# First expert stage: the down step one expert behind, routing and norms dealt out anew, paced sends, sorted rows in two loads, gathered rows in attention's output slots

## The chip, the cores and the metric

The kernel runs on one core of a Trainium2 chip. The metric is the device time of one execution in microseconds; before the change it is 783.23 us, the median of three runs (780.76 to 787.34).

## The reference, cut to what matters

x is 4 x 512 tokens of width 128. Four residual blocks follow one another, each behind a layer norm:

```
x = x + SSM(norm(x))          # a linear scan over time, 64 complex states, an output product with W_out
x = x + MoE(norm(x))          # 8 experts, hidden 256, the best 2 of each token, gates from sigmoids
x = x + Attention(norm(x))    # 16 heads of 64, relative position bias, softmax over 512 keys, no mask
x = x + MoE(norm(x))          # the same weights as above

# MoE, per token t:
logits = t @ router_w.T;  top 2;  g = sigmoid(top) / (sum + 1e-10)
out    = sum over the 2 experts of  g_e * ((silu(t @ w_gate[e]) * (t @ w_up[e])) @ w_down[e])
```

Everything is float32. The kernel multiplies in a faster format of TensorE (fp32r) and keeps the accuracy by splitting operands in a high and a low part: "three" is the group of three matmuls hi x hi, lo x hi, hi x lo.

## The kernel before, in words

**Units.** The 2048 tokens are 16 tiles of 128, or 4 chunks of 512 (one chunk is one batch element). Every engine has its order of work written out by hand (the `@block` functions at the end of the file), and semaphores tie them together; there is no planner.

**State-space part** (to about 47 us). VectorE (DVE) computes the states of each chunk with four operations (lines 2112 to 2121), TensorE (PE) the outputs (`ssm_out`, line 1859).

**First expert stage** (about 47 to 202 us), in two ways at once:
- Chunk 0 is done *dense*: every expert over all 512 tokens. For each expert `dense_gate_up` (12 matmuls of 512 columns, two halves), `dense_silu` on ScalarE (ACT), `dense_products` on DVE (line 500), `dense_down` on PE (16 small matmuls, line 481), `dense_add` on DVE (line 508). Hidden values lie in two buffers, so the product of expert e waits for the down step of expert e-2; `dense_gate_up(e)` waits for the products of expert e-1.
- Meanwhile chunks 1 to 3 are *routed*. Group 0 is chunk 1, group 1 is chunks 2 and 3. DVE does the routing in small operations (`group_shared`, `group_sum`, `group_max`, `group_index`, `group_mask`, `group_start`, `group_slots`, `group_blocks`, `group_weights`), PE the logits and the counting (`group_logits`, `group_count`). GpSimd (POOL) then sends the normalised rows to slots sorted by expert in DRAM, one indirect DMA of 128 rows for each tile and choice (`scatter_rows`, line 691; 8 for group 0, 16 for group 1). SyncE's queue (SP) waits for all sends of a group and loads the sorted rows back with one DMA (`load_sorted`, line 1772).
- The sorted rows are *blocks* of 128 rows of one expert each, 15 of group 0 and 23 of group 1, in quads of four. `blocks_first` runs one block after another: gate and up (line 301 to 303), a turn of the hidden values (line 768), down (line 801). A quad is turned by `sorted_turn` (line 721); the first quad of group 1 is turned behind block 12. The expert of a block comes from `group_blocks`, read into a PE register (`block_expert`; line 667 writes it).
- POOL's sends are spread over PE's progress by waits (`third_of_step`, then one per block).

**Attention** (about 202 to 675 us). Steps n = 0 to 127, 32 for each batch element, r is the step in its element. PE does scores (line 1113), turns of probabilities (1128), the product with v (1146) and one *job* per step (`job`): projections, values, output projections, and turns of normalised chunks (`ln_turn`, line 374). DVE adds the bias and finds the maximum (line 1309), and among other things does the norms ahead of attention in small pieces (`layer_norms`) and adds the gathered expert outputs to x (`combine`, line 962). POOL normalises probabilities (line 1711) and, in the first 16 steps, gathers the expert outputs of group 1 (`gather_rows`, line 698). SP loads the bias bands of the 16 heads in five parts (`load_band`, line 1768); before a head's first use DVE waits for its part (`BAND_WAIT`). The gathered rows of group 1 lie where the last three heads' bands belong, so the fifth part waits for all 24 combines.

**Second expert stage** (about 675 us to the end): the same blocks in three groups; its code is touched where `load_sorted`, `sorted_turn` and `block_spread` are.

## Time and profile before

| | us |
|---|---|
| median of three runs | 783.23 |
| the profiled execution | 783.74 |
| span of its profile (first to last instruction) | 781.9 |
| PE busy | 710.0 (91%) |
| DVE busy | 550.9 (70%) |
| ACT busy | 451.8 (58%) |
| POOL busy | 310.2 (40%) |
| TensorE's mean granted clock, 1 is full | 0.964 |

How to read it: all times are microseconds from the first instruction of the span. A PE that counts as busy may run at half clock: the granted clock is 1.0 at 2.4 GHz and 0.5 at 1.2 GHz. An instruction's row shows when it started, how long it took, and in brackets how long its engine had stood idle and what ended that.

### The profile page before, as it was taken

The numbers are of one execution on the slowest core, as the hardware profiler recorded it, in microseconds if no ns is written. First come the engines' busy times: TensorE is split into PE (matmuls) and PEld (weight loads), VectorE is DVE, ScalarE is ACT, GpSimd is POOL, SyncE is SP. The second block draws the span as 40 slices with busy tenths as digits, with TensorE's granted clock in tenths as the row PEclk, the third lists the DMA queues.
The fourth block names the chain that finished last, engine by engine and source line by source line (L and its number), as shares of the span: only waits on it lengthen the run. The fifth ranks groups of instructions, "written<-read, shape, count | busy, mean of one in ns | idle before, by whom it ended". The sixth has DMA issues, their size and how long they took to land.

```text
span 781.9 us, 14138 instructions
## 1 busy us (share of the span) xinstructions
PE 710.0 (91%) x4316; PEld 495.2 (63%) x4316; DVE 550.9 (70%) x1723; ACT 451.8 (58%) x1096; POOL 310.2 (40%) x391
## 2 busy tenths in 40 slices
PE   4985969489889897999999999999999999998998
PEld 2673857377656555666566667566666666587786
DVE  7965346245689866776976676976698978477476
ACT  5445203245567754775775776676756677555454
POOL 1071315111277522343433443343335676613452
PEclk9978889799999998999999999999999999999999
DMA  9900023412610011000000000006000332031522
GB/s 243 249 0 5 14 64 132 122 43 64 219 42 21 11 32 41 1 1 1 1 1 1 1 2 1 1 1 180 1 1 11 111 93 82 18 89 49 137 75 58
DMA packets 51527, 43.37 MB, mean 55 GB/s; under 512 B 3216, under 2 KB 45840, under 8 KB 51456
## 3 DMA queue, kind: packets, MB, share of 16 engines
q1 hardware_dynamic: 48128, 35.63, 16.1%
q0 software_dynamic: 3328, 6.83, 2.9%
q8 instruction: 39, 0.64, 0.3%
q14 instruction: 32, 0.26, 0.1%
HBM read 26.70 MB, written 15.75 MB: 54 GB/s over the span
## 4 chain that ended last, share of the span: by engine, by line
PE 70%; DVE 17%; issue 6%; ACT 4%; another core or an unknown queue 1%; DMA 1%; POOL 0%; SPq 0%; DVEq 0%; ACTq 0%; POOLq 0%
PE psum L1146 13%; PE psum L1113 10%; PE psum L1128 9%; PE psum L301 8%; PE psum L303 6%; PE psum L302 6%; PE psum L801 5%; DVE prob L1309 4%; PE psum L1070 4%; PE psum L768 3%; PE psum L481 2%; DVE probT L1316 1%; PE psum L721 1%; DVE qkT_lo L1323 1%; ACT prob L1568 1%
## 5 line engine op out<-in xcount | busy, mean ns | idle before, releaser
L1711 POOL TENSOR_SCALAR prob<-prob,ones 128x512 f32<-128x512 f32 x256 | 175.4, 698 | 266.4 <-DVE ones L1295 265.9
L1568 ACT ACTIVATE prob<-prob,ones 128x512 f32<-128x512 f32 x256 | 183.8, 720 | 138.2 <-DVE ones L1309 138.2
L1309 DVE CUSTOM_DVE_ANT_0 prob<-psum,bias_band 128x512 f32<-128x512 f32 x256 | 161.5, 687 | 65.1 <-PE psum L1113 57.8
L1128 PE MATMUL psum<-ident,prob 128*128 128x128 f32 x1024 | 125.8, 274 | 6.8 <-DVE ones L1309 6.4
L1128 PEld LDWEIGHTS psum<-ident,prob 128*128 128x128 f32 x1024 | 115.2, 141 | 18.3 <-issue 10.0
L1146 PE MATMUL psum<-probT,v 128*64 128x512 f32 x512 | 126.3, 615 | 0.0
L1316 DVE COPY probT<-psum 128x512 f32<-128x512 f32 x128 | 82.2, 678 | 8.1 <-PE psum L1128 8.1
L1574 ACT COPY probT<-psum 128x512 f32<-128x512 f32 x128 | 74.1, 579 | 1.0 <-PE psum L1128 0.2
L817 DVE TENSOR_TENSOR hid_s<-silu_s,psum 128x256 f32<-128x256 f32 x91 | 37.6, 418 | 43.0 <-ACT silu_s L810 32.6
L1146 PEld LDWEIGHTS psum<-probT,v 128*64 128x64 f32 x512 | 31.5, 138 | 56.8 <-issue 55.8
L810 ACT ACTIVATE silu_s<-psum 128x256 f32<-128x256 f32 x91 | 35.1, 387 | 55.4 <-PE psum L303 48.4
L801 PE MATMUL psum<-ws_down,hT 128*128 x364 | 58.8, 285 | 1.6 <-issue 0.9
L1113 PEld LDWEIGHTS psum<-qkT_hi 64*128 64x128 f32 x256 | 24.0, 183 | 54.7 <-issue 50.0
L1113 PE MATMUL psum<-qkT_hi 64*128 64x512 f32 x256 | 57.3, 444 | 0.9 <-ACT v L1583 0.6
L801 PEld LDWEIGHTS psum<-ws_down,hT 128*128 128x128 f32 x364 | 49.0, 195 | 4.6 <-issue 3.4
L1113 PE MATMUL psum<-qkT_lo,qkT_hi 64*128 64x512 f32 x256 | 50.5, 391 | 0.0
L1113 PE MATMUL psum<-qkT_hi,qkT_lo 64*128 64x512 f32 x256 | 50.3, 389 | 0.0
L1323 DVE TENSOR_TENSOR qkT_lo<-psum,qkT_hi 128x512 fp32r<-128x512 f32 x64 | 44.0, 687 | 7.7 <-ACT qkT_hi L1563 7.0
L1568 ACT ACTIVATION_READ_ACCUMULATOR prob<-prob,ones 128x1 f32 x256 | 48.5, 189 | 0.0
L712 POOL TENSOR_TENSOR ws_lo<-ws_raw,ws_hi 128x512 fp32r<-128x512 f32 x16 | 22.6, 1422 | 56.1 <-DVE ln_shift L347 28.3
L301 PE MATMUL psum<-ws_hi,sortedT_hi 128*128 x91 | 43.3, 476 | 0.6 <-issue 0.6
L768 PE MATMUL psum<-ident,hid_s 128*128 128x128 f32 x182 | 36.3, 282 | 3.4 <-DVE ones L667 2.5
(306 smaller groups left out, 1282.8 us busy)
## 6 DMA issues: line engine op xcount, KB each, us to landing
bias_band<-bias_rows SPq DMA_DIRECT2D x16, 448.0 KB, 4.9
ys<-y SPq DMA_DIRECT2D x16, 256.0 KB, 4.9
ws_down<-in_w_down SPq DMA_DIRECT2D x4, 512.0 KB, 10.3
sorted<-xs SPq DMA_DIRECT2D x2, 960.0 KB, 6.2
ws_raw<-in_w_gate SPq DMA_DIRECT2D x2, 768.0 KB, 6.8
ws_raw<-in_w_up SPq DMA_DIRECT2D x2, 768.0 KB, 8.6
xs<-zero SPq DMA_DIRECT2D x1, 1472.0 KB, 10.5
xs<-x_norm SPq DMA_DIRECT2D x1, 1472.0 KB, 6.8
```

The source lines that it names most:

```text
L301: nc.tensor.matmul(dst, lh, rh, start=start, stop=False)
L768: last = nc.tensor.transpose(bank[HT_BANK + i % 2][:, h * P:(h + 1) * P], s_hid[stage_of(i)][:, i % 4, h * P:(h + 1) * P], ident[:, :])
L801: last = nc.tensor.matmul(bank[y_home(i)][:, j * P:(j + 1) * P], hT[stage_of(i)][:, i % 3, h * P:(h + 1) * P], ws_down[stage_of(i)][:, bas ...
L1113: last = nc.tensor.matmul(bank[scores_home(n) + h][:, :], lq[rows, 0, q], rk[rows, 1, :], start=(i == 0), stop=(i == 2))
L1128: last = nc.tensor.transpose(bank[turned_home(n) + h][:, j * P:(j + 1) * P], prob[:, n % PROBS, h, j * P:(j + 1) * P], ident[:, :])
L1146: last = nc.tensor.matmul(bank[PV_BANK][h * DK:(h + 1) * DK, :], v[:, kt, col], probT[:, u % 2, h, kt, :], start=(kt == 0), stop=(kt == QT ...
L1309: nc.vector.tensor_tensor_reduce(out=prob[:, buf, h, :], in0=bank[scores_home(n) + h][:, :], in1=row_bias, scale=-1.0, scalar=NEG_START, o ...
L1316: nc.vector.tensor_copy(probT[:, u % 2, 1, :, qt * P:(qt + 1) * P], bank[turned_home(n) + 1][:, :].rearrange("p (k q) -> p k q", k=QT)).th ...
L1323: nc.vector.tensor_tensor(qkl[u % 2][:, i, :], bank[home][:, :], qkh[u % 2][:, i, :].bitcast(F32), ALU.subtract).then_inc(a_pl, 1)
L1568: nc.scalar.activation(prob[:, buf, h, :], prob[:, buf, h, :], ACT.Exp, bias=peak[:, buf, h:h + 1], scale=-1.0, accum_out=total[:, buf, h: ...
L1574: nc.scalar.copy(probT[:, u % 2, 0, :, qt * P:(qt + 1) * P], bank[turned_home(n)][:, :].rearrange("p (k q) -> p k q", k=QT)).then_inc(a_ea, 1)
L1711: nc.gpsimd.tensor_scalar(prob[:, buf, h, :], prob[:, buf, h, :], inv[:, buf, h:h + 1], 1.0, ALU.mult, ALU.mult).then_inc(a_n, 1)
```

## The change: what it does

1. **PE's order in the dense part.** The down step of expert e now follows the gate and up step of expert e+1 (before: of e+2). Turns, counts and logits of the routed chunks are placed anew between them.
2. **The bias rows** (four small matmuls, two copies by ACT) move from behind expert 1 to ahead of the last `ssm_out`, into banks 2 and 3; the second half of expert 0 waits for the copies.
3. **DVE's and ACT's orders** in the dense part: routing of group 0 and of group 1 earlier, the low part of a chunk and the sums later; ACT loads the table for silu right behind the exponentials (`dense_table`).
4. **POOL** starts its splitting of weights only when the last states are done (before: when the first norms were).
5. **Sends:** those of group 0 wait one third of a step longer in terms of PE's progress; those of group 1 are released two blocks earlier (block i-4 in place of i-2), two of them by the last down steps.
6. **`load_sorted`** (all five groups): two DMAs, the first four blocks and then the rest, with a semaphore each.
7. **`group_blocks(1)`** runs at block 12 instead of 14.
8. **Attention:** the gathered rows of group 1 go to `R(18)`, which is four of the five slots of attention's output `oT`; they are gathered choice by choice, with a semaphore for each part of four tiles; one combine per step in steps 8 to 23 instead of two per step in eight steps; the copies into slots 1 to 4 wait for the combines that empty them; the fifth part of the bands no longer waits. Chunk 1 is normalised in steps 3 to 9, chunks 2 and 3 together in the second batch element, and their turns move to (0, 18), (1, 18) and (2, 2).

The diff, cut to its core:

```diff
@@ -160,7 +160,7 @@
-             enumerate((R(84), IN_BAND(48), R(0), R(8)))]
+             enumerate((R(84), R(18), R(0), R(8)))]
@@ -462,6 +464,8 @@
         for half in range(2):
+            if e == 0 and half == 1:
+                pe.wait_ge(s_ev, 6)
@@ -473,7 +477,7 @@
             pe.wait_ge(GS["wd0"], 32)
-            pe.wait_ge(s_ev, 6)
+            pe.wait_ge(m_x, 4)
@@ -556,7 +560,11 @@
-        dve.wait_ge(GS["lg"], 1 + STAGE.index(stage))
+        if stage == 0:
+            dve.wait_ge(m_o, CH - 1)
+            dve.wait_ge(ld_late, 32)
+        else:
+            dve.wait_ge(GS["lg"], 1 + STAGE.index(1))
@@ -694,7 +709,7 @@
-        landed = GS["gd"][STAGE[g]][tile // QT]
+        landed = GS["gc"][2 * r + n // QT] if g == 1 else GS["gd"][STAGE[g]][tile // QT]
@@ -714,7 +729,7 @@
-        pe.wait_ge(GS["ld"][g], 16)
+        pe.wait_ge(GS["ld" if b == 0 else "ld2"][g], 16)
@@ -922,6 +937,11 @@
+
+    def dense_table(act):
+
+        act.wait_ge(ld_late, 32)
+        nc.scalar.activation(GRP[0]["spare"], iota8[:, 0:1], ACT.Silu)
@@ -1007,8 +1027,8 @@
             return "p", b, 0, r - 26
-        if (b, r) in ((0, 14), (0, 19), (1, 18)):
-            return "t", 2, 1 + ((0, 14), (0, 19), (1, 18)).index((b, r))
+        if (b, r) in ((0, 18), (1, 18), (2, 2)):
+            return "t", 2, 1 + ((0, 18), (1, 18), (2, 2)).index((b, r))
@@ -1353,30 +1373,40 @@
...
+            if b > 0:
+                norm_in_steps(3, b - 1, b, r - 12)
+                if r == 1:
+                    group_weights_start(dve, 1)
+                if r == 2:
+                    group_weights_end(dve, 1)
+                norm_in_steps(2, 1, 2, r - 3)
+                if 8 <= r < 8 + 4 * QT:
+                    part, n = (r - 8) // QT, (r - 8) % QT
+                    if n == 0:
+                        dve.wait_ge(GS["gc"][part], 16 * QT)
+                    dve.wait_ge(GS["cb"], c_done[0])
+                    combine(dve, 1, part // 2, part % 2 * QT + n)
+            if b == 1:
+                norm_in_steps(2, 2, 4, r - 2)
+
+        def norm_in_steps(k, c0, c1, at):
+            steps = QT * (c1 - c0) // 2
+            if at == 0:
+                if k == 2:
+                    dve.wait_ge(GS["cb"], 2 * QT * (c1 - 1))
+                ln_stats(dve, k, c0, c0 + 1)
+            if at == 1:
+                if c1 > c0 + 1:
+                    ln_stats(dve, k, c0 + 1, c1)
+                ln_moments(dve, k, c0, c1)
+            if at == 2:
+                ln_start(dve, k, c0, c1)
+                ln_newton(dve, k, c0, c1)
+            if at in (3, 4):
+                ln_newton(dve, k, c0, c1)
+            if 5 <= at < 5 + steps:
+                ln_norm(dve, k, c0 * QT + 2 * (at - 5), c0 * QT + 2 * (at - 5) + 2)
@@ -1428,7 +1458,7 @@
                 ln_low(dve, 2, 0, XT_BANK)
-            if i == 14:
+            if i == 12:
@@ -1576,6 +1606,8 @@
             act.wait_ge(a_pv, QT * u + QT)
+            if 1 <= u <= 4:
+                act.wait_ge(GS["cb"], 2 * QT + QT * u)
@@ -1691,13 +1723,15 @@
         for i in range(2 * QT):
-            third_of_step(3 * 4 + i)
+            third_of_step(3 * 4 + 1 + i)
                 third_of_step(3 * 7 + i)
+            elif i < 5:
+                pool.wait_ge(DN["dn"], i + 4)
             else:
-                pool.wait_ge(GS["gu"], i - 2)
+                pool.wait_ge(GS["gu"], i - 4)
@@ -1711,7 +1745,7 @@
-                gather_rows(pool, 1, n // 2, n % 2)
+                gather_rows(pool, 1, n % (2 * QT), n // (2 * QT))
@@ -1769,7 +1803,9 @@
-            sp.dma_start(xs_in[g][:, :, :], xs_dram[g].rearrange("(b p) d -> p b d", p=P)).then_inc(GS["ld"][g], 16)
+            of_block = xs_dram[g].rearrange("(b p) d -> p b d", p=P)
+            sp.dma_start(xs_in[g][:, 0:4, :], of_block[:, 0:4, :]).then_inc(GS["ld"][g], 16)
+            sp.dma_start(xs_in[g][:, 4:, :], of_block[:, 4:, :]).then_inc(GS["ld2"][g], 16)
@@ -1787,7 +1823,6 @@
         load_band(3)
-        sp.wait_ge(GS["cb"], 3 * 2 * QT)
@@ -1909,6 +1944,8 @@
         ln_turn(pe, 1, 1, 5)
+        pe.wait_ge(m_z, 3 * (CH - 1) + 1)
+        bias_rows()
@@ -1917,26 +1954,25 @@
         group_logits(pe, 0, 5)
         dense_gate_up(pe, 0)
         dense_gate_up(pe, 1)
-        pe.wait_ge(m_x, 4)
-        bias_rows()
+        dense_down(pe, 0)
+        dense_gate_up(pe, 2)
+        dense_down(pe, 1)
         pe.wait_ge(DN["rt"], 1)
         ln_turn(pe, 1, 2, 4)
-        dense_gate_up(pe, 2)
-        dense_down(pe, 0)
+        dense_gate_up(pe, 3)
         pe.wait_ge(LN[1]["lo"], 3)
-        ln_turn(pe, 1, 3, 4)
-        dense_gate_up(pe, 3)
-        dense_down(pe, 1)
-        group_count(pe, 0, 5)
+        group_count(pe, 0, 4)
+        pe.wait_ge(GS["rs"], 1)
+        ln_turn(pe, 1, 3, 5)
+        dense_down(pe, 2)
         dense_gate_up(pe, 4)
-        dense_down(pe, 2)
-        group_logits(pe, 1, 4)
+        group_logits(pe, 1, 5)
+        dense_down(pe, 3)
         dense_gate_up(pe, 5)
-        dense_down(pe, 3)
+        dense_down(pe, 4)
+        dense_gate_up(pe, 6)
         pe.wait_ge(GS["pb"], 1)
-        dense_gate_up(pe, 6)
-        dense_down(pe, 4)
-        group_count(pe, 1, 5)
+        group_count(pe, 1, 4)
         dense_down(pe, 5)
         blocks_first()
         enter()
@@ -1994,22 +2030,23 @@
         ln_apply(act, 1, 1, 0)
         ln_high(act, 1, 0, 4)
         ln_high(act, 1, 1, 5)
+        for r in range(2):
+            act.wait_ge(s_tp, 5 + r)
+            nc.scalar.copy(bias_row[:, r * BANK:(r + 1) * BANK], bank[2 + r][0:H, :]).then_inc(s_ev, 1)
         split_high(act, 0, 4)
         dense_silu(act, 0)
         dense_silu(act, 1)
         group_exp(act, 0)
         dense_exp(act)
+        dense_table(act)
+        split_high(act, 0, 5)
         ln_apply(act, 1, 2, 1)
-        for r in range(2):
-            act.wait_ge(s_tp, 5 + r)
-            nc.scalar.copy(bias_row[:, r * BANK:(r + 1) * BANK], bank[6 + r][0:H, :]).then_inc(s_ev, 1)
+        dense_silu(act, 2)
         ln_apply(act, 1, 3, 1)
-        split_high(act, 0, 5)
-        dense_silu(act, 2)
         ln_high(act, 1, 2, 4)
         split_high(act, 0, 6)
         dense_silu(act, 3)
-        ln_high(act, 1, 3, 4)
+        ln_high(act, 1, 3, 5)
         split_high(act, 0, 7)
         for e in range(4, E):
             dense_silu(act, e)
@@ -2042,7 +2079,7 @@
                                     ALU.subtract).then_inc(s_al, 1)
-        pool.wait_ge(LN[1]["rs"], 1)
+        pool.wait_ge(m_zt, B)
@@ -2137,6 +2174,7 @@
         residual(2)
+        group_shared(dve, 0)
@@ -2144,40 +2182,38 @@
         group_max(dve, 0)
         dense_index(dve)
         dense_products(dve, 0)
+        group_index(dve, 0, 0, QT)
         ln_stats(dve, 1, 2, 4)
         ln_moments(dve, 1, 2, 4)
         dense_products(dve, 1)
         ln_scale(dve, 1, 2, 4)
         ln_shift(dve, 1, 2, 4)
-        dve.wait_ge(ld_late, 32)
+        group_mask(dve, 0)
+        dense_products(dve, 2)
         dense_weights(dve)
         dense_pick(dve)
-        dense_products(dve, 2)
+        ln_low(dve, 1, 2, 4)
         dense_add(dve, 0)
-        group_shared(dve, 0)
-        group_index(dve, 0, 0, QT)
-        group_mask(dve, 0)
-        ln_low(dve, 1, 2, 4)
         dense_products(dve, 3)
+        group_start(dve, 0, 4)
+        group_slots(dve, 0)
+        ln_low(dve, 1, 3, 5)
         dense_add(dve, 1)
-        group_start(dve, 0, 5)
-        group_slots(dve, 0)
-        ln_low(dve, 1, 3, 4)
         dense_products(dve, 4)
+        group_sum(dve, 1, 5)
+        group_max(dve, 1)
+        group_index(dve, 1, 0, 2 * QT)
         dense_add(dve, 2)
-        group_blocks(dve, 0)
+        group_mask(dve, 1)
         dense_products(dve, 5)
         dense_add(dve, 3)
-        group_sum(dve, 1, 4)
-        group_max(dve, 1)
-        group_index(dve, 1, 0, 2 * QT)
         dense_products(dve, 6)
+        group_start(dve, 1, 4)
+        group_slots(dve, 1)
         dense_add(dve, 4)
-        group_mask(dve, 1)
+        group_blocks(dve, 0)
+        dense_products(dve, 7)
         dense_add(dve, 5)
-        group_start(dve, 1, 5)
-        group_slots(dve, 1)
-        dense_products(dve, 7)
         dense_add(dve, 6)
         sorted_low(dve, 0)
...
```

## Rows read from the trace of the kernel before

**Rows 1.** Stages: us; PE, PEld, DVE, ACT, POOL busy (instructions); clock; DMA share; GB/s

```profile
45.40:121.60 76.20, 59.91 (x296) 51.17 (x296) 38.93 (x181) 19.75 (x37) 23.02 (x19) 0.80 0.08 22
121.60:201.80 80.20, 65.02 (x395) 53.26 (x393) 36.74 (x103) 33.08 (x90) 20.92 (x22) 0.91 0.30 90
201.80:327.50 125.70, 111.18 (x663) 69.47 (x664) 101.28 (x307) 77.60 (x189) 60.79 (x80) 0.96 0.17 55
327.50:441.90 114.40, 113.36 (x724) 73.04 (x722) 83.77 (x240) 79.10 (x190) 43.70 (x64) 1.00 0.01 1
159.20:162.60 3.40, 3.40 (x13) 3.00 (x14) 0.15 (x1) 0.90 (x3) 0.00 (x0) 0.50 0.00 0
```

**Rows 2.** PE in order of time: start, duration, idle before and what ended it

```profile
45.40 2.77 PE L1859 MATMUL psum<-state_out,bias_band 128*128 128x128 f32 x16 [2.37 <-DVE bias_band L2121]
65.16 1.09 PE L374 MATMUL psum<-ident,x_norm 128*128 128x128 f32 x4 [3.81 <-ACT x_norm L367]
78.34 1.11 PE L374 MATMUL psum<-ident,x_norm 128*128 128x128 f32 x4 [5.56 <-DVE xT_lo L389]
100.89 0.54 PE L301 MATMUL psum<-xT_hi,ws_hi 128*128 128x512 f32 x1 [2.65 <-DVE dense_hid L500]
110.92 0.44 PE L625 MATMUL psum<-route_first,iota 128*128 128x72 f32 x2 [3.66 <-DVE route_first L617]
152.42 1.09 PE L721 MATMUL psum<-ident,sorted 128*128 128x128 f32 x4 [10.38 <-issue]
159.20 0.66 PE L768 MATMUL psum<-ident,hid_s 128*128 128x128 f32 x2 [2.52 <-DVE ones L667]
```

**Rows 3.** PE in order of time: a gate/up and down pair, logits, first block

```profile
87.16 0.47 PE L301 MATMUL psum<-xT_hi,ws_hi 128*128 128x512 f32 x1 [0.60 <-DVE dense_hid L500]
91.67 0.26 PE L577 MATMUL psum<-router_hi_lo,xT_hi 128*128 128x16 f32 x1
93.46 0.48 PE L301 MATMUL psum<-xT_hi,ws_hi 128*128 128x512 f32 x1
121.63 0.48 PE L301 MATMUL psum<-ws_hi,sortedT_hi 128*128 x1
```

**Rows 4.** Line 2116 and line 2121, all four states: duration min/median/max ns

```profile
L2116 DVE TENSOR_TENSOR_SCAN bias_band<-cols,bias_band x4: 1224/1224/2178, 21.5 to 41.0; 128x512 f32<-128x512 f32 x4
L2121 DVE TENSOR_TENSOR bias_band<-bias_band x4: 1224/1226/2107, 22.8 to 43.2; 128x1024 f32<-128x1024 f32 x4
```

**Rows 5.** DVE in order of time: the pair of products of expert 5

```profile
100.06 1.29 DVE L500 TENSOR_TENSOR dense_hid<-dense_silu,psum 128x512 f32<-128x512 f32 x2 [4.97 <-remote]
```

**Rows 6.** POOL and SP in order of time, last send, loads; DMA issues, us to landing

```profile
142.28 0.96 POOL L691 DMA_INDIRECT xs<-x_norm,ones  x1 [1.24 <-PE psum L303]
144.59 0.79 SPq L1772 DMA_DIRECT2D sorted<-xs  x1
sorted<-xs SPq DMA_DIRECT2D x1, 960.0 KB, 6.1
sorted<-xs SPq DMA_DIRECT2D x1, 0.5 KB, 7.7
```

**Rows 7.** DVE in order of time, attention: starts of steps 18, 20, 24, 26

```profile
266.89 0.69 DVE L1309 CUSTOM_DVE_ANT_0 prob<-psum,bias_band 128x512 f32<-128x512 f32 x1 [0.15 <-PE psum L1113]
276.50 0.69 DVE L1309 CUSTOM_DVE_ANT_0 prob<-psum,bias_band 128x512 f32<-128x512 f32 x1 [2.99 <-PE psum L1113]
296.13 0.69 DVE L1309 CUSTOM_DVE_ANT_0 prob<-psum,bias_band 128x512 f32<-128x512 f32 x1 [6.53 <-issue]
304.65 0.69 DVE L1309 CUSTOM_DVE_ANT_0 prob<-psum,bias_band 128x512 f32<-128x512 f32 x1 [0.66 <-PE psum L1113]
```

**Rows 8.** SP's waits, total us, times, longest; line 962: duration min/median/max ns

```profile
SPq L1768 <- DVE x_res L962: 81.7, 1, 81.7
L962 DVE SCALAR_TENSOR_TENSOR x_res<-y_rows,ones,x_res x16: 339/494/845, 239.3 to 288.8; 128x128 f32<-128x128 f32 x16
```

**Rows 9.** Line 691, POOL's sends in the first stage: duration min/median/max ns

```profile
L691 POOL DMA_INDIRECT xs<-x_norm,ones x24: 956/961/1161, 91.3 to 142.3; - x24
```

More of the change, by code:

```diff
@@ L205, in build @@
         named = lambda g, sizes: [(f"{name}/{g}", size) for name, size in sizes]
-        first = carve([route_first[0]], 7 * KB, SHARED + named(0, group_sizes(0, False)) + named(1, group_sizes(1, False)))
+        first = carve([route_first[0]], 7 * KB, SHARED + [("spare/0", 1)] + named(0, group_sizes(0, False)) + named(1, group_sizes(1, False)))
         kept = carve([ones[:, KEEP_AT:P]], P - KEEP_AT, named(0, group_sizes(0, True)) + named(1, group_sizes(1, True)))
@@ L265, in ln_sems @@
         def ln_sems(k):
-            return {n: sem(f"ln{k}_{n}") for n in ("dve", "rs", "xn", "t", "hi", "lo")}
+            return {n: sem(f"ln{k}_{n}") for n in ("dve", "xn", "t", "hi", "lo") + (("rs",) if k < 2 else ())}
         LN = [ln_sems(k) for k in range(4)]
@@ L276, in build @@
         GS["ld"] = [sem(f"grp_ld{g}") for g in range(len(GROUPS))]
+        GS["ld2"] = [sem(f"grp_ld2{g}") for g in range(len(GROUPS))]
         GS["yd"] = [sem(f"grp_yd{g}") for g in range(LAST_G)]
-        GS["gd"] = [[None] + [sem(f"grp_gd0{c}") for c in range(1, CH)], [sem(f"grp_gd1{c}") for c in range(CH - 1)]]
+        GS["gd"] = [[None, sem("grp_gd01")], [sem(f"grp_gd1{c}") for c in range(CH - 1)]]
+        GS["gc"] = [sem(f"grp_gc{i}") for i in range(4)]
         a_p = sem("a_p")
@@ L669, in group_weights, with group_weights_start @@
         def group_weights(dve, g):
-            gw, gsum, n = by_tile(g, "gw", 2), GRP[g]["gsum"].unsqueeze(2), tiles_of(g)
+            group_weights_start(dve, g)
+            group_weights_end(dve, g)
+        def group_weights_start(dve, g):
+            gw, gsum = by_tile(g, "gw", 2), GRP[g]["gsum"].unsqueeze(2)
             dve.wait_ge(GS["ex"], g + 1)
@@ L674, in group_weights, with group_weights_end @@
             group_link(dve, nc.vector.tensor_tensor(gsum, gw[:, :, 0:1], gw[:, :, 1:2], ALU.add))
+        def group_weights_end(dve, g):
+            gw, gsum, n = by_tile(g, "gw", 2), GRP[g]["gsum"].unsqueeze(2), tiles_of(g)
             group_link(dve, nc.vector.tensor_scalar(gsum, gsum, GATE_EPS, None, ALU.add))
@@ L1369, in layer_norms @@
-                if b == 0:
-                    if r == 5:
-                        group_weights(dve, 1)
-                    for c, begin in ((2, 9), (3, 20)):
-                        if begin <= r < begin + 4:
-                            choice, half = (r - begin) // 2, (r - begin) % 2
-                            if r == begin:
-                                dve.wait_ge(GS["gd"][0][c], 16 * 2 * QT)
-                            dve.wait_ge(GS["cb"], c_done[0])
-                            for n in range(2):
-                                combine(dve, 1, choice, (c - 2) * QT + 2 * half + n)
+                if b > 0:
+                    norm_in_steps(3, b - 1, b, r - 12)
@@ L1873, in bias_rows @@
                 for r in range(2):
-                    nc.tensor.matmul(bank[6 + r][0:H, :], table[:, :], oh[:, r * BANK:(r + 1) * BANK], start=True,
+                    nc.tensor.matmul(bank[2 + r][0:H, :], table[:, :], oh[:, r * BANK:(r + 1) * BANK], start=True,
                                      stop=True).then_inc(s_tp, 1)
```

15 lines of the change are left out of this document (1 added, 14 removed).

## The prediction

> **What bounds the kernel now.** I read the stages first, then PE in order of time through the weak ones, then what ended PE's idle times there, then SP's waits. By stage [rows 1] the kernel is two kinds of thing. In the second batch element of attention PE is busy 113.4 of 114.4 us at full clock: nothing to win there. In the dense part it is busy 59.9 of 76.2 at a mean granted clock of 0.80, in the blocks 65.0 of 80.2 at 0.91, and the first batch element of attention takes 125.7 us where the second takes 114.4. So the time lies in waits, and in the half clock that follows them.
>
> In the dense part the reader should see five long idle times of PE [rows 2]: 2.37 (behind the states), 3.81 (for a normalised chunk), 5.56 (for a low part, which on DVE stands behind products that wait for a down step), 2.65 (for products that wait for a down step), 3.66 (for a routing mask). In the blocks there are two: 10.38 before the first rows of group 1, and 2.52 for the block table that DVE writes in line 667. PE comes out of such a wait at 1.2 GHz: behind the last one the next 3.4 us are granted 0.50 [rows 1].
>
> What stands behind the 10.38: the last send goes out at 142.28, SP issues the load at 144.59, and it lands some 7.7 later [rows 6]. PE had finished block 12 at 152.42 - 10.38 = 142.04. In attention DVE stands idle 6.53 ahead of step 24 [rows 7], and SP's longest wait in that queue, 81.7 us, is for a combine [rows 8]: the fifth part of the bands is issued only when the gathered rows above it are used up.
>
> **The change, part by part.** The sum is made against the profiled execution, 783.74 us, 0.5 above the median of the three runs.
>
> *A. Dense part, to the first block (121.63 [rows 3]).* A gate/up and down pair at full clock is 91.67 - 87.16 = 4.51, 16 small matmuls are 93.46 - 91.67 = 1.79 [rows 3]. In the new order PE has: the bias rows (four matmuls, an estimate of 1.9), now in the idle 2.37, from 43.0 to 44.9; then three times 16 small matmuls for the last output and the logits and 16 more in two turns, two counts and the first quad's turn, 4 x 1.8 = 7.2; and 8 x 4.51 = 36.1. Without any wait that is 44.9 + 43.3 = 88.2.
>
> The states end sooner too: the scan and the last product of chunk 3 took 2.18 and 2.11 where the other three chunks took 1.22 each [rows 4], while POOL split weights; POOL now starts behind them, so they are ready at about 43.5 and not 45.4, and the bias rows, not the states, end last. POOL's own work is then 4 us later; the first piece is wanted at 48.5, and four pieces are only wanted by 60.
>
> Walking the new order, these waits stay: 0.9 where gate/up 3 wants the product of expert 2 (on DVE behind the norm of chunks 2 and 3 and the mask of group 0, on ACT behind the normalisation of chunk 2); 0.9 before the turn of chunk 3, for the low part of chunk 2; 0.3 for the first sum; 1.0 for the first rows of group 0, whose last send is released by expert 6 at about 82 and whose first four blocks land near 89.5. The old waits for a down step go, because down e-1 now runs before the product of e+1 needs its buffer. One more stall I keep: the products at 100.06 started when an unknown queue released them [rows 5], and 2.65 - 0.7 = 1.9 of PE's idle there has no cause in the program. So 88.2 + 3.1 + 1.9 = 93.2, and A is worth 121.6 - 93.2 = 28.4. What is late next is DVE: its 38.9 busy us [rows 1] now have to fit in 48. Bounds: no wait at all, 33.4; three returns to half clock and twice the waits, 15.
>
> The waits that stay are all shorter than those of [rows 2], so I count full clock from 45 on. The silu table is loaded as often as before, only earlier; the extra activation beside it is one element wide. Both are covered by ACT's slack, 19.8 busy of 76.2 [rows 1]; without that cover they would cost under 1.5.
>
> *B. First rows of group 1.* The slots of group 1 are known at about 85 and no longer stop anything. The last send now waits for block 10 instead of 12. Thirteen blocks took 142.04 - 121.63 = 20.4, so 1.57 each: the last send comes 3.1 earlier against the blocks, the issue with it. A load of four blocks I take at 3.9: eight blocks more made 1.6 us more (7.7 against 6.1, [rows 6]), so 0.2 a block, and 6.1 - 11 x 0.2. In the old time scale that is 144.59 - 3.1 + 3.9 = 145.4 against 142.04: a wait of 3.4 and not 10.4. B is worth 7.0. Bounds: a first load as slow as the whole one leaves 7.2 (B 3.2); none left, 10.4. The rest, 19 blocks, is wanted three blocks later, when it has landed. SP issues one DMA more per group, under 0.8 each [rows 6], with nothing urgent queued behind it. In the second expert stage no wait of PE is for a load, so I count nothing there.
>
> *C. The block table.* At block 12 instead of 14 it is written while PE waits for the rows: the 2.52 goes, and with it 3.4 us at half clock, 1.7. C is 4.2; at least the 2.5.
>
> *D. Attention.* Steps 18 to 26 took 304.65 - 266.89 = 37.8 [rows 7]; at the second element's 114.4 / 32 = 3.58 a step they take 28.6. Two things made the difference: the turn in step 19, whose norm ended in step 18 (DVE idle 2.99 ahead of step 20), and the band. Both go: the turn of chunk 2 moves to the next element, the band is issued right behind the others at about the time attention starts. That is 9.2. Against it: two norms in one go in steps 2 to 10 of the second element, about 2, and a turn in a step that had no job, 0.7. For it: the same norms are gone from the first element, which paid about as much. I take 9; bounds 11.3 (the first element as fast as the second) and 4 (the band alone, with the norms costing fully).
>
> The change adds one wait: ACT's copies into slots 1 to 4, in steps 14, 18, 22, 26, wait for combines done by steps 11, 15, 19, 23. ACT's exponentials are queued behind it, and PE's product with v behind the bank. Three steps are 10 us of cover, and the gathers run four steps ahead of the combines; I cost it at nothing. Without the cover each late us would count in full.
>
> The 16 combines read two operands from SBUF beside POOL's normalisation. They took 339 to 845 ns, 494 in the middle [rows 8]. The Trainium skill, "SBUF — State Buffer", section "Who interferes with whom", says that such a pair locks a shared port, and that the one that starts second waits for all of the first. By that rule every combine, now alone in its step, could pay what the worst one paid, 16 x (845 - 494) = 5.6 us more, and the sum would be 740; the trace agrees with the rule on the states [rows 4], but its combines mostly paid a third of that, so I leave the sum.
>
> **Sum.** 28.4 + 7.0 + 4.2 + 9 = 48.6; 783.7 - 48.6 = 735.
>
> **Rivals.**
> 1. *DVE becomes the bound of the dense part*, 0.17. For it: 38.9 of 48 busy, every expert passes through it, and one stall on it already has no cause. Waits like the old ones bring the half clock with them. Half of A goes: 735 + 14 = 749. Against it: its products and sums start when ready in my walk, with gaps.
> 2. *The rows of group 1 stay as late*, 0.06. Its 16 sends need 16 x 1.26 = 20 us after the slots in any case, and the first load may land no sooner than the whole. B goes: 742.
> 3. *Attention gives nothing back*, 0.07: the wait only moves from the band to the copies, or DVE, busy 101.3 of 125.7 [rows 1], holds the first element where it is. 744.
> 4. *Slower: sends stretched beside DVE*, 0.04. POOL's 24 sends now run while DVE is busy all the time, and group 1's rows hang on all 24. They start at about 70, and the load lands 6.2 behind the last; with 1.26 a send (0.96 [rows 9] and an estimate of 0.3 between two) they are never the only bound. If a send took 4 us, it would land at 24 x 4.3 + 70 + 6.2 = 179 instead of 117 (93.2 + 20.4 + 3.4): 735 + 62 = 797. It decides from 3.4 us a send on. Against it: all 24 took 0.96 to 1.16 [rows 9], at times beside DVE. The Trainium skill, same page, section "SBUF: two separate sides", has a rule for it: descriptors of GpSimd's DMAs wait while DVE runs a two-port operation, with 3.1 us instead of 0.62 as its example; by that figure the sum would be about 776, no change. By that rule sends would have stretched here already, and no row does.
>
> Nothing in the diff suggests that an edit is without effect; the rest, 0.03, I give to a time within 1% for causes that I don't see.
>
> **Numbers.** My forecast, 0.63: 735, its own range 725 to 746. The low end of the range is all bounds at their best, 33.4 + 10.4 + 4.2 + 11.3 = 59.3: 724. The high end takes in the rivals 1 to 3 and the low bounds of A, B and D, 15 + 3.2 + 4.2 + 4 = 26.4: 757. Within 1% is about what a measurement of this kernel can't tell from no change. Faster by over 1%: 0.93; within 1%: 0.04; slower: 0.03.
>
> **What would show it.** Right: the first block starts near 93 with the clock at 1.0 from 45 on; the first quad of group 1 is turned with 3 to 4 us of PE idle ahead; no idle at block 15; step 24 without DVE's idle, and the first element of attention near 116. Wrong: products on DVE that start more than 2 us after their inputs; a granted clock of 0.5 between 50 and 90; sends over 2 us; ACT's copies into `oT` released by DVE's combines; the second element of attention over 118.

## The result, and the profile after

The new kernel takes 742.07 us (median of 10 runs, 738.91 to 744.79), the kernel before 781.95 beside it (10 runs): a ratio of 0.9482, 95% interval 0.9458 to 0.9505. The forecast was 735; the time lies in its range, 724 to 757, and in the likeliest case's own range, 725 to 746, but 7 us above the number. The profiled execution took 740.87 us with a span of 739.1, 42.8 less than that of before, where the sum had 48.6.

The stages of the new kernel, in the columns of [rows 1]; the last two lines are two short stretches, read for their clock:

```profile
45.40:93.90 48.50, 46.16 (x288) 40.28 (x286) 41.85 (x178) 20.31 (x37) 26.87 (x23) 0.96 0.13 39
93.90:117.00 23.10, 19.28 (x110) 14.13 (x110) 14.24 (x49) 9.75 (x27) 11.47 (x12) 1.00 0.44 142
117.00:165.50 48.50, 46.12 (x289) 38.38 (x290) 23.04 (x56) 23.28 (x63) 7.58 (x8) 0.96 0.29 78
165.50:276.20 110.70, 104.74 (x654) 66.98 (x656) 91.13 (x260) 77.11 (x187) 60.28 (x80) 1.00 0.18 62
276.20:394.50 118.30, 115.04 (x722) 73.42 (x720) 90.76 (x274) 79.00 (x190) 43.45 (x64) 0.99 0.00 1
61.70:67.70 6.00, 5.39 (x18) 3.95 (x18) 5.25 (x17) 4.47 (x10) 1.27 (x1) 0.72 0.00 0
117.00:127.00 10.00, 9.96 (x56) 8.71 (x57) 3.94 (x8) 4.63 (x12) 0.00 (x0) 0.83 0.59 170
```

The dense part is now PE's: 46.2 of 48.5 us busy, against 59.9 of 76.2 [rows 1]. The first element of attention is shorter by 14, but the second, which PE had filled, is longer by 4: the line of it shows 115.0 busy of 118.3 and a clock of 0.99 where [rows 1] have 113.4 of 114.4 and 1.00.

The new kernel in order of time, PE and SP (start, duration, work, idle before and what ended it): the rows that answer to [rows 2, 3, 6].

```profile
42.73 1.89 PE L1909 MATMUL psum<-onehot,table_sb 32*16 32x512 f32 x4
61.74 0.63 PE L376 MATMUL psum<-ident,x_norm 128*128 128x128 f32 x4 [1.26 <-ACT x_norm L369]
62.94 0.47 PE L303 MATMUL psum<-xT_hi,ws_hi 128*128 128x512 f32 x1 [0.58 <-DVE dense_hid L504]
93.89 0.49 PE L303 MATMUL psum<-ws_hi,sortedT_hi 128*128 x1 [0.34 <-DVE sortedT_lo L750]
112.86 0.37 SPq L1807 DMA_DIRECT2D sorted<-xs  x1
117.03 0.63 PE L736 MATMUL psum<-ident,sorted 128*128 128x128 f32 x4 [2.83 <-issue]
141.71 0.71 PE L816 MATMUL psum<-ws_down,hT 128*128 x4 [1.50 <-issue]
```

The five long idle times of [rows 2] are gone from the dense part; 1.26 and 0.58 are left, and the half clock once, at 61.7 to 67.7. The first quad of group 1 waits 2.83 instead of 10.38. The last row has no counterpart before.

The starts of steps 0, 32, 64, 96 and 126 of attention (DVE, the first bias addition of a step), first in the new kernel:

```profile
165.50 0.69 DVE L1329 CUSTOM_DVE_ANT_0 prob<-psum,bias_band 128x512 f32<-128x512 f32 x1 [0.33 <-PE psum L1133]
276.15 0.69 DVE L1329 CUSTOM_DVE_ANT_0 prob<-psum,bias_band 128x512 f32<-128x512 f32 x1 [2.48 <-PE psum L1133]
394.53 0.69 DVE L1329 CUSTOM_DVE_ANT_0 prob<-psum,bias_band 128x512 f32<-128x512 f32 x1 [2.48 <-PE psum L1133]
511.41 0.69 DVE L1329 CUSTOM_DVE_ANT_0 prob<-psum,bias_band 128x512 f32<-128x512 f32 x1 [2.48 <-PE psum L1133]
622.85 0.68 DVE L1329 CUSTOM_DVE_ANT_0 prob<-psum,bias_band 128x512 f32<-128x512 f32 x1
```

and in the kernel before:

```profile
202.82 0.69 DVE L1309 CUSTOM_DVE_ANT_0 prob<-psum,bias_band 128x512 f32<-128x512 f32 x1 [0.34 <-PE psum L1113]
327.54 0.69 DVE L1309 CUSTOM_DVE_ANT_0 prob<-psum,bias_band 128x512 f32<-128x512 f32 x1 [2.48 <-PE psum L1113]
441.88 0.69 DVE L1309 CUSTOM_DVE_ANT_0 prob<-psum,bias_band 128x512 f32<-128x512 f32 x1 [2.48 <-PE psum L1113]
555.38 0.69 DVE L1309 CUSTOM_DVE_ANT_0 prob<-psum,bias_band 128x512 f32<-128x512 f32 x1 [2.48 <-PE psum L1113]
665.64 0.68 DVE L1309 CUSTOM_DVE_ANT_0 prob<-psum,bias_band 128x512 f32<-128x512 f32 x1
```

With the first block and the turn of group 1's first quad these cut both spans into the terms of the sum:

| stretch | before | new | gain | forecast |
|---|---|---|---|---|
| A, to the first block | 121.63 | 93.89 | 27.7 | 28.4 |
| B, to group 1's first turn | 30.79 | 23.14 | 7.6 | 7.0 |
| C, to step 0 | 50.40 | 48.47 | 1.9 | 4.2 |
| D, element 1 | 124.72 | 110.65 | 14.1 | |
| D, element 2 | 114.34 | 118.38 | -4.0 | |
| D, element 3 | 113.50 | 116.88 | -3.4 | |
| D, element 4, to step 126 | 110.26 | 111.44 | -1.2 | |
| D together | 462.82 | 457.35 | 5.5 | 9 |
| to the end of the span | 116.26 | 116.25 | 0.0 | 0 |

A and B came out as walked. Of the 5.8 us that are missing, 3.5 are D's and 2.3 C's (A's 0.7 less and B's 0.6 more cancel); the elements 2 to 4 give back 8.6 of what element 1 wins.

Where they lose it: the new kernel around step 50 (PE and DVE in order of time; the two rows of line 1329 start steps 50 and 52), and below it PE's waits between 276 and 640 us (line, who ended it: total us, times, longest).

```profile
340.64 0.69 DVE L1329 CUSTOM_DVE_ANT_0 prob<-psum,bias_band 128x512 f32<-128x512 f32 x1 [0.16 <-PE psum L1133]
344.95 0.68 DVE L360 TENSOR_SCALAR x_norm<-x_res,ln_mean_var,ln_rstd 128x128 f32<-128x128 f32 x2
345.77 0.63 PE L376 MATMUL psum<-ident,x_norm 128*128 128x128 f32 x4 [2.14 <-DVE x_norm L360]
350.83 0.69 DVE L1329 CUSTOM_DVE_ANT_0 prob<-psum,bias_band 128x512 f32<-128x512 f32 x1 [3.08 <-PE psum L1133]
```

```profile
PE psum L376 <- DVE x_norm L360: 5.9, 3, 2.1
```

Step 50 is step 18 of the second element. DVE writes the last two normalised tiles of chunk 0 at its end, and the turn of the chunk, PE's job of step 19, stands waiting for them. It happens three times, once in each element from the second on.

### The profile page after: what moved, and what is told of

Its sections match the earlier page's. It is cut to its first block, busy times and chain, and to the rows that moved or that the text cites. A ratio compares the mean times of both kernels' runs of the same rounds, so it can differ in the third digit from the quotient of the medians.

```text
span 739.1 us, 14144 instructions
## 1 busy us (share of the span) xinstructions
PE 696.6 (94%) x4316; PEld 483.6 (65%) x4316; DVE 550.5 (74%) x1712; ACT 452.0 (61%) x1097; POOL 306.1 (41%) x391
## 4 chain that ended last, share of the span: by engine, by line
PE 75%; DVE 16%; issue 4%; ACT 3%; POOL 0%; DMA 0%; DVEq 0%; ACTq 0%; POOLq 0%
PE psum L1166 15%; PE psum L1148 11%; PE psum L1133 11%; PE psum L303 8%; PE psum L305 6%; PE psum L304 6%; PE psum L816 6%; PE psum L1090 4%; DVE prob L1329 3%; PE psum L783 3%; DVE probT L1336 1%; PE psum L736 1%; PE psum L485 1%; DVE ln_stats L318 1%; ACT prob L1598 1%
## 5 line engine op out<-in xcount | busy, mean ns | idle before, releaser
L1148 PE MATMUL psum<-ident,prob 128*128 128x128 f32 x1024 | 124.3, 273 | 2.2 <-DVE ones L1329 1.8
L832 DVE TENSOR_TENSOR hid_s<-silu_s,psum 128x256 f32<-128x256 f32 x91 | 37.7, 418 | 45.4 <-ACT silu_s L825 33.4
L816 PEld LDWEIGHTS psum<-ws_down,hT 128*128 128x128 f32 x364 | 48.5, 193 | 7.0 <-issue 6.0
L1593 ACT CAST qkT_hi<-psum 128x512 fp32r<-128x512 f32 x64 | 37.1, 580 | 2.4 <-PE psum L305 1.5
L727 POOL TENSOR_TENSOR ws_lo<-ws_raw,ws_hi 128x512 fp32r<-128x512 f32 x16 | 20.5, 1288 | 43.3 <-DVE bias_band L2158 32.7
```

The lines of the kernel that those rows point to most:

```text
L816: last = nc.tensor.matmul(bank[y_home(i)][:, j * P:(j + 1) * P], hT[stage_of(i)][:, i % 3, h * P:(h + 1) * P], ws_down[stage_of(i)][:, bas ...
L1148: last = nc.tensor.transpose(bank[turned_home(n) + h][:, j * P:(j + 1) * P], prob[:, n % PROBS, h, j * P:(j + 1) * P], ident[:, :])
```

## Experiments

Each was run beside the kernel before; a ratio is to that, with its 95% interval. A difference to the new kernel is (ratio - 0.9482) x 782.

**The norm one step sooner.**

```
-                    norm_in_steps(3, b - 1, b, r - 12)
+                    at = r - 12
+                    if at == 0:
+                        ln_stats(dve, 3, b - 1, b)
+                        ln_moments(dve, 3, b - 1, b)
+                    if at == 1:
+                        ln_start(dve, 3, b - 1, b)
+                    if 1 <= at <= 3:
+                        ln_newton(dve, 3, b - 1, b)
+                    if 4 <= at <= 5:
+                        first = (b - 1) * QT + 2 * (at - 4)
+                        ln_norm(dve, 3, first, first + 2)
```

> Changed against the new kernel: only the norm of the expert stage's own chunk (k=3), in the second to fourth element of attention, gets its old spacing back: statistics and moments both in step 12, the start and first Newton pass in step 13, two passes in 14 and 15, the four normalised tiles in 16 and 17, one step sooner than in the new kernel, whose turn on TensorE stayed in step 19. Theory (the norm became a step late for its turn): the step pairs that hold the turn took 10.19, 9.6 and 8.45 us in the new kernel against 6.64, 5.8 and 6.55 before, so 3.5 + 3.8 + 1.9 = 9.2 us come back, 742.1 - 9.2 = 733 us, and the waits of PE for a normalised tile in line 376 (5.9 us, 3 times) go. Rival (the second and third element are longer because the norms of chunks 2 and 3 and their two turns are done there, DVE work that stays): within 2 us of 742.

735.57 us, ratio 0.9376 (0.9347 to 0.9406): 8.3 less than the new kernel. PE's waits for this chunk's turns shrink to one of 0.2, now for DVE's low part of a chunk (same view, 277 to 635 us):

```profile
PE psum L376 <- DVE xT_lo L391: 0.2, 1, 0.2
```

The time from one even step to the next, as differences of the starts of line 1329 (1309 before), in us; all other pairs of elements 2 to 4 differ by at most 0.22, but those at 34, 36 and 66 (below):

```
pair starting at      44    50    76    82   108   114
before               7.90  6.64  7.90  5.80  7.97  6.55
new                  7.05 10.19  7.05  9.60  7.05  8.45
norm one step sooner 7.91  6.66  7.90  5.78  7.96  6.53
norm from step 11    7.25  6.66  7.24  5.79  7.73  6.53
before, norm late    7.04  8.56  7.04  9.61  7.04  8.46
```

The theory stands and the rival falls: the three turns are back at their old times. But the 9.2 us were too much: what the new spacing had won, statistics and moments in two steps instead of one (pairs 44, 76, 108), is lost again, 2.6 us; elements 2 to 4 gain 6.8 (step 32 to step 126 takes 339.95 us instead of 346.70). The ratio's 8.3 has an interval of 5.9 to 10.6, which holds that.

**The norm from step 11 on.**

```
-                if r == 12 and b > 0:
+                if r == 11 and b > 0:
                     dve.wait_ge(a_x, part_count(b - 1, 1))
...
-                    norm_in_steps(3, b - 1, b, r - 12)
+                    norm_in_steps(3, b - 1, b, r - 11)
```

> Changed against the new kernel: the norm of the expert stage's own chunk (k=3) keeps the new kernel's spread (statistics in one step, moments in the next), but all of it begins in step 11 and not 12, so that its last tiles are ready in step 17. Theory (late for its turn; what the first experiment gave back in steps 12 to 13 was statistics and moments in one step): the pairs of steps with the turn take 6.65, 5.8 and 6.55 us as before, and the pairs 12 to 13 stay at 7.05 instead of 7.9, since the statistics now lie in the pair 10 to 11, which PE fills for 8.96 us; 742.1 - 9.2 = 733, some 2.6 below the first experiment. Rival (the statistics lengthen the pair 10 to 11 as much as they did 12 to 13): as the first experiment, 735 to 736.

732.16 us, ratio 0.9372 (0.9332 to 0.9411). By the pairs it keeps both gains but for 0.2, 0.2 and 0.7, and pairs 42, 74 and 106 grow by 0.1 to 0.2, since statistics there lie beside PE's own long step; elements 2 to 4 gain 8.0 against the new kernel's (338.74 us from step 32 to step 126), 1.2 more than in the first experiment. So the theory holds in the trace, at 8.0 of its 9.2; the two ratios don't tell these two kernels apart. It beats both the kernel before and the new one.

**The same step late in the kernel before.**

```
                         ln_stats(dve, k, c, c + 1)
-                        ln_moments(dve, k, c, c + 1)
+                        if k == 2:
+                            ln_moments(dve, k, c, c + 1)
+                        else:
+                            begin += 1
+                    elif k == 3:
+                        begin += 1
+                        if r == begin:
+                            ln_moments(dve, k, c, c + 1)
```

> Changed against the kernel before, not the new one: only the norm of the expert stage's own chunk (k=3) is spread over one step more, as in the new kernel (moments in step 13, normalised tiles in 17 and 18), with its turn left in step 19. Theory: the three pairs of steps with the turn grow by 3.5, 3.8 and 1.9 us, and the three pairs 12 to 13 shrink by 0.85 each: 782 + 9.2 - 2.6 = 788.6. Rival (the turn was late in the new kernel for the sake of other norms and turns beside it): within 2 us of 782.

Ratio 1.0084 (1.0047 to 1.0120), 6.6 us slower, as the theory has it. In the trace elements 2 to 4 take 343.4 us up to step 126, 5.3 more than before. PE's waits in elements 2 to 4 now hold the new kernel's row:

```profile
PE psum L374 <- DVE x_norm L358: 5.8, 3, 2.1
```

So the step alone makes the loss, without any other part of the change. Pair 50 cost only 8.56 here; more on that at the end.

**The band's wait.**

```
             load_band(3)
+            sp.wait_ge(GS["cb"], 3 * 2 * QT)
             load_band(4)
```

> Changed against the new kernel: SP's wait for the combines ahead of the fifth part of the bands is put back, though the gathered rows no longer lie there. Theory (of the 14.1 us that the first element of attention got shorter, the 6.5 us of idle ahead of step 24 were the band's): 742.1 + 5 to 7 = 747 to 749, with the idle at step 24 back on DVE. Rival (the step's wait was the turn's and the norms' doing): under 2 us.

746.88 us, ratio 0.9509 (0.9470 to 0.9547): +2.1, and at most 5.1. The time doesn't show the theory's 5 to 7, and its interval holds no difference too. In the trace the mechanism is as expected; SP issues the fifth part at 246.42, and DVE stands before step 24 as in [rows 7]:

```profile
246.42 1.27 SPq L1802 DMA_DIRECT2D bias_band<-bias_rows  x3
252.86 0.69 DVE L1329 CUSTOM_DVE_ANT_0 prob<-psum,bias_band 128x512 f32<-128x512 f32 x1 [6.47 <-DMA bias_band<-bias_rows]
```

Pairs 22 and 24 take 11.67 and 9.00 instead of 6.94 and 6.95, so element 1 is 6.8 longer. Part of it doesn't reach the time: in this execution pairs 50 and 82 cost 8.56 and 7.96 at full clock, together 3.3 less than in the new kernel. Whether that is always so isn't settled; the wait's worth in element 1 is.

**One load for group 1.**

```
+                if g == 1:
+                    sp.dma_start(xs_in[g][:, :, :], of_block).then_inc(GS["ld"][g], 16)
+                    return
...
```

> Changed against the new kernel: the sorted rows of group 1 come in one load of 23 blocks again, not in one of 4 and one of 19; the other groups keep two. Theory: the first quad then waits for the whole, which has taken 5.4 to 7.7 us where the load of 4 blocks took 4.2 from its issue to the turn: PE's idle of 2.8 us ahead of group 1's first quad grows by 1.5 to 3.5, 743.5 to 746. Rival (all packets of both loads share the queues, so the first part comes no sooner): within 0.7 of 742.

747.06 us, ratio 0.9529 (0.9494 to 0.9565), +3.7. SP's load and PE's turn:

```profile
113.38 0.79 SPq L1808 DMA_DIRECT2D sorted<-xs  x1
121.94 1.08 PE L736 MATMUL psum<-ident,sorted 128*128 128x128 f32 x4 [7.82 <-issue]
```

From issue to turn the whole takes 8.6 us, four blocks 4.2 (112.86 to 117.03). The two loads are worth 7.82 - 2.83 = 5.0 us of idle, more than the theory's 1.5 to 3.5.

**Group 1's sends as before.**

```
-                elif i < 5:
-                    pool.wait_ge(DN["dn"], i + 4)
                 else:
-                    pool.wait_ge(GS["gu"], i - 4)
+                    pool.wait_ge(GS["gu"], i - 2)
```

> Changed against the new kernel: group 1's sends from the fourth on are released by blocks 1 to 13 (send i by block i-2) again, and not by down steps 7 and 8 and blocks 1 to 11. Theory: the last send leaves two blocks later, 2 x 1.57 = 3.1 us, and so do the load and the first rows of group 1: PE idles 5.9 us instead of 2.8, 742.1 + 3 to 4 = 745 to 746. Rival (the rows hang on the load, not on the last send): within 1 of 742.

745.10 us, ratio 0.9504 (0.9468 to 0.9539): +1.7, an interval that holds the rival too. The trace is clearer; the first turn of group 1:

```profile
119.38 0.87 PE L736 MATMUL psum<-ident,sorted 128*128 128x128 f32 x3 [5.48 <-issue]
```

5.48 - 2.83 = 2.7 us of idle. With the 5.0 of the loads that is 7.7, as much as all of B.

**The block table at block 14.**

```
-                if i == 12:
+                if i == 14:
                     group_blocks(dve, 1)
```

> Changed against the new kernel: the block table of group 1 is written behind block 14's product again, not block 12's. Theory: PE's idle of 2.5 us ahead of block 15 comes back, with up to 1.7 us of half clock behind it: 742.1 + 2.5 to 4.2 = 744.6 to 746.3. Rival (the table no longer ends a wait, since the new kernel lost about as much in a stall of 1.5 us at 140 to 142): 742, within 1.

745.99 us, ratio 0.9509 (0.9481 to 0.9537), +2.1. The old idle time of [rows 2] is back, in PE's order of time:

```profile
123.38 0.41 PE L783 MATMUL psum<-ident,hid_s 128*128 128x128 f32 x2 [2.52 <-DVE ones L675]
```

and the ten microseconds from the turn on, in this kernel and in the kernel before (columns as in [rows 1]):

```profile
118.20:128.20 10.00, 7.48 (x39) 6.24 (x40) 3.33 (x8) 3.26 (x8) 0.00 (x0) 0.83 0.54 158
```

```profile
152.40:162.40 10.00, 7.46 (x28) 6.24 (x29) 2.32 (x6) 2.47 (x6) 0.00 (x0) 0.67 0.08 24
```

The 2.5 us are shown. The half clock behind them isn't: here 0.83 was granted, as in the new kernel without that wait; only before it was 0.67, 1.6 us more.

**The down step two experts behind.**

```
-            dense_down(pe, 0)
             dense_gate_up(pe, 2)
-            dense_down(pe, 1)
+            dense_down(pe, 0)
...
-            dense_down(pe, 2)
+            dense_down(pe, 1)
             dense_gate_up(pe, 4)
...
```

> Changed against the new kernel: in the dense part the down step runs two experts behind its gate/up again; all else (turns, counts, the norms and routing on DVE, sends, loads) keeps its new order. Theory (the old waits for a down step were a large part of what the dense part lost): the first product of each expert from 2 on then waits for the down step that PE runs behind that expert's gate/up, and the next gate/up waits for the product, about 1 us of product and latency for each of 6 experts, and some half clock behind them: 742.1 + 5 to 10 = 747 to 752. Rival (the gain of the dense part came from the norms and the routing being dealt out anew, and the down step's place matters little): under 2 us.

750.68 us, ratio 0.9581 (0.9543 to 0.9618), +7.7, as the theory has it. PE's waits between 45 and 101 us, and the first block:

```profile
PE psum L303 <- DVE dense_hid L504: 6.1, 5, 1.9
```

```profile
100.83 0.49 PE L303 MATMUL psum<-ws_hi,sortedT_hi 128*128 x1 [0.34 <-issue]
```

The first block is 6.9 later, which is a quarter of A's 27.7. The rest wasn't taken apart: it goes with the new order of norms, routing and small matmuls, but no run shows the share of each.

**The weights split sooner.**

```
-            pool.wait_ge(m_zt, B)
+            pool.wait_ge(LN[1]["rs"], 1)
```

> Changed against the new kernel: POOL starts to split weights as soon as the first norm's scale is known, as before, and not behind the last state product. Theory: the last two steps of chunk 3's states run beside POOL again and take about 2.1 us instead of 1.2 each, so the bias rows and all behind them start 1 to 1.9 us later: 743 to 744. Rival (the states are not what PE waits for; bias rows and the turn hide it): within 0.5 of 742, or sooner by as much since weights are split sooner.

743.67 us, ratio 0.9516 (0.9472 to 0.9559): the interval holds no difference and the theory's. In order of time, DVE's last two steps of the states and what PE waits for:

```profile
40.72 2.18 DVE L2153 TENSOR_TENSOR_SCAN bias_band<-cols,bias_band 128x512 f32<-128x512 f32 x1
42.94 2.10 DVE L2158 TENSOR_TENSOR bias_band<-bias_band 128x1024 f32<-128x1024 f32 x1
45.09 3.14 PE L1894 MATMUL psum<-state_out,bias_band 128*128 128x128 f32 x13 [0.56 <-DVE bias_band L2158]
54.62 0.47 PE L303 MATMUL psum<-xT_hi,ws_hi 128*128 128x512 f32 x1 [1.38 <-POOL ws_lo L727]
```

and the second of them in the new kernel, where POOL starts at 43.33:

```profile
42.02 1.23 DVE L2158 TENSOR_TENSOR bias_band<-bias_band 128x1024 f32<-128x1024 f32 x1
```

Beside POOL's subtractions both take 2.1 to 2.2 us, alone 1.2. By the Trainium skill, "SBUF — State Buffer", section "Who interferes with whom", a DVE operation with two inputs in SBUF and a GpSimd operation that reads SBUF lock each other out of a shared port; the trace agrees. PE waits 0.56 longer for it. The view puts the 1.38 down to POOL's `ws_lo`, but by the code PE waits there for the product of expert 0, which DVE starts at 53.78; ahead of that product two scans of the routing (lines 569 and 572) take 2.02 and 2.16 us beside POOL, where they take 1.15 and 1.07 in the new kernel.

**The bias rows behind gate/up 1.**

```
...
             ln_turn(pe, 1, 1, 5)
-            pe.wait_ge(m_z, 3 * (CH - 1) + 1)
-            bias_rows()
             ssm_out(3)
...
             dense_gate_up(pe, 1)
+            pe.wait_ge(m_x, 4)
+            bias_rows()
             dense_down(pe, 0)
...
```

> Changed against the new kernel: the four matmuls of the bias rows run behind gate/up 1 again, in banks 6 and 7, with their two copies on ACT behind the silu of expert 1; they no longer fill the time in which PE waits for the states. Theory: PE idles ahead of the last output for up to 1.9 us and the rows cost their 1.9 us later, and the first down step waits for their banks to be copied out: first block 1.9 to 4 later, 744 to 746. Rival (PE is not what the first experts wait for; split weights or silu are): within 1 of 742.

740.85 us, ratio 0.9452 (0.9413 to 0.9491): not slower. The expected 2 to 4 us missed: PE waits 0.50 and not up to 1.9 for the last states, which are ready by 43.27. The first block starts at 93.70, though PE idles twice more, in order of time:

```profile
50.83 0.47 PE L303 MATMUL psum<-xT_hi,ws_hi 128*128 128x512 f32 x1 [0.98 <-DVE dense_hid L502]
56.37 2.02 PE L483 MATMUL psum<-ws_down,dense_hid 128*128 128x128 f32 x16 [0.76 <-ACT bias_row L2036]
```

The 1.26 us before the turn of chunk 2 are gone for it, and with them the half clock at 61.7 to 67.7 (60 to 70 us: 1.00 granted, 0.83 in the new kernel). That wait was set by ACT, not by PE, so here PE's work could lie ahead of it at no cost.

**Both.** The norm from step 11 on, with the bias rows behind gate/up 1.

> Changed against the new kernel: the norm from step 11 on, as in the kernel beside it, and the bias rows behind gate/up 1 again, as in the experiment on their place. Theory (that place is worth nothing): within 1.5 us of the kernel beside it, 733. Rival (the rows behind gate/up 1 are better, since the half clock at 63 to 67 us stays away): 730 to 731.

731.79 us, ratio 0.9347 (0.9309 to 0.9386). Within 1.5 us of the norm alone by the medians, about 2 by the ratios, whose intervals overlap: the place of the bias rows is worth nothing that can be told.

## Why the forecast was right, and where it was wrong

**A, right.** 93.89 for 93.2. The bias rows at 42.73 for 43.0, the states' last product at its short time, no wait for a down step but through products; DVE, with 41.85 busy of 48.5, did not become the bound (first rival). The waits were other ones than walked: 1.26 for ACT's normalisation of chunk 2, which the walk did not have, 0.58 for expert 2's product (0.9 walked), 0.34 before the first block. The 1.9 kept for a stall without a cause didn't come; in its place the clock fell once, at 61.7 to 67.7, where "full clock from 45 on" stood: 0.72 of 6.0 us, 1.7 us. Of the walk's 3.1 + 1.9 above bare work the rows show 2.2 + 1.7, the rest lies in PE's own work: the sum held because its misses were small and of both signs, and in that much it was luck. The stage's rows, [rows 1] and the new kernel's, also say what A was made of. Of 27.7 us, 14.0 were idle time (76.2 - 59.9 before, 48.5 - 46.2 now), and 13.7 were PE's busy time on nearly the same matmuls (59.9 to 46.2), with the clock up from 0.80 to 0.96.

**B, right,** 7.6 for 7.0, with 2.8 us of idle for 3.4 and 4.2 from load to turn for 3.9. Its two halves were taken apart: 2.7 for the sends, 5.0 for the loads. The second rival is out, though its time, 742, is the one that came: the missing time lies in C and D. The bound for a slow first load, 7.2 of idle, was near the 7.8 measured with one load. The fourth rival is out too: the 24 sends took 954 to 1157 ns.

**C, too large,** 1.9 for 4.2. The idle 2.5 went as said, and 1.6 of half clock (0.67 to 0.83 in ten microseconds), though the experiment doesn't tie that to the table. What the step left out is a new stall: 1.50 before the row at 141.71, and 0.65 just ahead of it. ACT and DVE stand still with PE there, in order of time:

```profile
140.92 0.38 ACT L825 ACTIVATE silu_s<-psum 128x256 f32<-128x256 f32 x1 [2.54 <-PE psum L305]
141.34 0.97 DVE L832 TENSOR_TENSOR hid_s<-silu_s,psum 128x256 f32<-128x256 f32 x2 [3.94 <-PE psum L783]
```

Counted through, the two silus in a row at 140.92 and 141.46 read products of PE that ended at 137.66 and 139.93. The same stall, 1.45 to 1.75, stands at the same line in seven experiments. It is missing with the norm a step sooner, with the norm from step 11 and with the down step two behind; but the kernel with the norm from step 11 and the bias rows has it (1.50), so the norm's place doesn't decide it. Its cause stays open. What it is worth shows where it is missing: with the norm from step 11 alone the stretch from the turn to step 0 takes 45.2 us (117.80 to 163.00), which would make C 5.2, and with the norm a step sooner 46.7.

**D, the step that failed,** 5.5 for 9. Its first half was too small: steps 18 to 26 took 26.6, where 28.6 was walked, since the mean of 3.58 a step holds longer steps, and the other pairs of element 1 became 3.0 us shorter together. So the first element took 110.7, where "near 116" stood. The step that stood for the band and the turn is shown (6.8 by the band's wait). The counter-item, two norms in one go and one turn, was forecast at 2.7 and took 1.8 (pairs 34, 36 and 66: 0.90, 0.46, 0.44). What failed is the assumption that the rest of elements 2 to 4 stays as it was: the function that now spreads the norms serves k=3 too, and spreads it over one step more, while its turn stays in step 19. The prediction had named just that as the cause of the first element's stall ("the turn in step 19, whose norm ended in step 18") and took it as gone; it had moved into three other elements, 9.25 us less 2.6 for the better spread. So the 5.5 is made of two misses of opposite sign. Without that, D would have been 12.1; with the norm from step 11 on it was 13.4 (462.82 - 449.38). The prediction's own sign for it came, the second element over 118: it took 118.4. One reading beside this was wrong without bearing on the sum: SP's 81.7 us before the fifth part was not its longest wait, a later one took 239.4.

The copies into the slots cost nothing, as forecast: ACT waits before them are all ended by PE's own product (line 1611: who ended the idle time, total us, times).

```profile
  PE psum L1166: 2.9, 8
```

The combines, now one a step, were no dearer (duration min, median, max in element 1, [rows 8] before):

```profile
L982 DVE SCALAR_TENSOR_TENSOR x_res<-y_rows,ones,x_res x16: 334/492/843, 200.0 to 244.2; 128x128 f32<-128x128 f32 x16
```

By the estimate made with the Trainium skill's rule on the shared port ("SBUF — State Buffer", "Who interferes with whom") they could have cost 5.6 us more; the median is 492 ns where it was 494, so leaving the sum was right; the worst again took 843, the middle one didn't. Of the third rival's loss, 744, the size nearly came; its mechanism, a wait moved to the copies, didn't.

## What to carry to other kernels

When a change puts work into a shared helper, list every caller, and for each ask when its consumer stands in the fixed order: the old caller may be the one that loses. A wait that a change removes in one place should be looked for wherever the same pair of producer and consumer repeats. Compare two kernels by the time from step to step; a row of such pairs shows at once what a stage's sum hides.

## What was not expected of the hardware

The same late turn costs more or less from one execution to the next, with the same code in attention. Pair 82 and its surroundings in the new kernel and in the kernel with the weights split sooner (columns as in [rows 1]):

```profile
456.10:469.70 13.60, 11.62 (x67) 6.52 (x64) 8.97 (x27) 6.99 (x17) 4.08 (x6) 0.87 0.00 1
```

```profile
458.40:470.40 12.00, 10.02 (x67) 6.10 (x64) 9.00 (x27) 7.01 (x17) 4.08 (x6) 1.00 0.00 1
```

9.60 us in the first, with a granted clock of 0.87, 7.96 in the second at full clock: a wait of 2 us was once followed by a stretch at 1.2 GHz and once not. Of the eight kernels with that turn four took 9.60 to 9.64 there, four 7.96 to 7.98.

Over a whole stage the spread is larger. The kernel before and the one with its norm late run the same code up to attention, and PE's four long waits in their dense parts agree to 0.12 us; but from 45.4 to 117.3 the granted clock was 0.79 in the first and 0.83 in the second, whose first block starts 4.3 us sooner:

```profile
117.37 0.48 PE L301 MATMUL psum<-ws_hi,sortedT_hi 128*128 x1
```

Against that execution A would be 23.5 and not 27.7. The first block of the seven kernels whose dense part is the new one's starts at 93.9 to 95.7, and the stretch from step 126 to the end, where the new kernel and its ten variants have the same code, took 115.7 to 119.6 us, so the 0.0 of the table's last line is in part luck. A term of 2 to 4 us can't be read from one profile by its stage alone; the pairs of steps of elements 2 to 4, which repeat to 0.2 us where the clock is full, do show one.
